# The expert combine of a transformer tower: loads over two queues, four groups of buffers, loop unrolled

## What was changed

The buffers go from two groups to four. Every group and choice has a semaphore of its own in place of one for both choices. SP loads the rows of first choices, and GpSimd, from its own queue, those of second choices; each load waits only until its own half of the group four before is added. DVE waits for the first choices, adds them, then waits for the second choices. All loops of the stage are unrolled in the program, so no address is computed at run time. The stores are as before.

```diff
--- before.py
+++ after.py
@@ -2681,42 +2681,43 @@
 
 def combine_experts(nc, H, gates, y_rows, rows_out, stored):
 
+
+    AHEAD = 4
     with ExitStack() as part:
         pt = Store(nc, part, "combine")
-        y = pt.sb("y", [P, 2, 2, TT, D])
-        loaded = [pt.sem("loaded_even"), pt.sem("loaded_odd")]
+        y = pt.sb("y", [P, AHEAD, 2, TT, D])
+        loaded = [[pt.sem(f"loaded{c}_{n}") for n in range(2)] for c in range(AHEAD)]
         added = pt.sem("added")
         with nc.Block() as block:
 
+            def load(eng, g, n):
+                c = g % AHEAD
+                if g >= AHEAD:
+                    eng.wait_ge(added, (g - AHEAD) * (2 * TT) + (n + 1) * TT)
+                eng.dma_start(y[:, c, n, :, :], y_rows[g * SEQ + n * TOKENS:g * SEQ + n * TOKENS + SEQ, :].rearrange("(k p) d -> p k d", p=P)
+                              ).then_inc(loaded[c][n], 16)
+
             @block.sync
             def _(sp):
-                def load(g, half):
-                    for n in range(2):
-                        sp.dma_start(y[:, half, n, :, :], y_rows[bass.ds(g * SEQ + n * TOKENS, SEQ), :].rearrange("(k p) d -> p k d", p=P)
-                                     ).then_inc(loaded[half], 16)
-
-                load(0, 0)
-                load(1, 1)
-                with sp.Fori(1, GROUPS // 2) as it:
-                    for half in range(2):
-                        g = it * 2 + half
-
-                        sp.wait_ge(added, g * (2 * TT) - 2 * TT)
-                        load(g, half)
+                for g in range(GROUPS):
+                    load(sp, g, 0)
+
+            @block.gpsimd
+            def _(pool):
+                for g in range(GROUPS):
+                    load(pool, g, 1)
 
             @block.vector
             def _(dve):
-                with dve.Fori(0, GROUPS // 2) as it:
-                    for half in range(2):
-                        g = it * 2 + half
-                        dve.wait_ge(loaded[half], it * 32 + 32)
-                        for n in range(2):
-                            if n:
-                                dve.wait_ge(added, g * (2 * TT) + TT)
-                            for k in range(TT):
-                                t = bass.ds(g * TT + k, 1)
-                                dst = H[:, t, :].rearrange("p t d -> p (t d)")
-                                dve.scalar_tensor_tensor(dst, y[:, half, n, k, :], gates[:, n, t], dst, ALU.mult, ALU.add).then_inc(added, 1)
+                for g in range(GROUPS):
+                    c = g % AHEAD
+                    for n in range(2):
+                        dve.wait_ge(loaded[c][n], 16 * (g // AHEAD + 1))
+                        if n:
+                            dve.wait_ge(added, g * (2 * TT) + TT)
+                        for k in range(TT):
+                            t = g * TT + k
+                            dve.scalar_tensor_tensor(H[:, t, :], y[:, c, n, k, :], gates[:, n, t:t + 1], H[:, t, :], ALU.mult, ALU.add).then_inc(added, 1)
 
             @block.scalar
             def _(act):
```

## What the kernel has to compute

```python
def _L1_ffn_ref(hidden_states, ln_gamma, ln_beta, router_w, w1, w2):   # T = 8192 tokens, D = 192
    x = _layernorm(hidden_states, ln_gamma, ln_beta)
    tokens = x.reshape(-1, D)
    probs = jax.nn.softmax(tokens @ router_w, axis=-1)
    topw, topi = jax.lax.top_k(probs, TOP_K)                            # TOP_K = 2
    topw = topw / jnp.sum(topw, axis=-1, keepdims=True)
    gates = gates.at[jnp.arange(T)[:, None], topi].set(topw)
    h = jax.nn.silu(jnp.einsum('td,edf->etf', tokens, w1))
    y = jnp.einsum('etf,efd->etd', h, w2)
    return residual + jnp.einsum('te,etd->td', gates, y)
...
h = h + _L1_ffn_ref(_layernorm(h, axis=-1), ...)
return h
```

## The kernel as it stood

| | |
|---|---|
| median of 3 runs | 4899.47 us (4895.44 to 4900.32) |
| the profiled execution | 4889.2 us |
| its span | 4887.2 us |
| busy PE / DVE / ACT / POOL | 83% / 59% / 44% / 22% of the span |
| first load of the last stage issued | 4812.25 us |
| last add of the stage starts | 4883.79 us |

### Profiler output for the unedited kernel

One profiled execution on the slowest core, in us unless ns is written; L12 is line 12 of the kernel. 1 busy time (PEld: TensorE's weight loads), 2 busy tenths in 40 slices (PEclk: granted clock), 3 DMA queues, 4 the chain that ended last, 5 costly groups with the idle time before them and its releaser, 6 DMA issues. The chain is left out here.

```text
span 4887.2 us, 75424 instructions
## 1 busy us (share of the span) xinstructions
PE 4069.6 (83%) x21066; PEld 2084.3 (43%) x21066; DVE 2877.0 (59%) x5216; ACT 2142.8 (44%) x4504; POOL 1086.9 (22%) x1330
## 2 busy tenths in 40 slices
PE   4669999996699999876888879799999547999992
PEld 3323333342223333342366646444444325777772
DVE  3978888747888888445244423177777766111114
ACT  2536666624366666442266612166565320222220
POOL 6730000005500000011022200022222211444440
PEclk8879999998799999995599989899999868999996
DMA  6642222203622222000011110154444111555556
GB/s 86 181 123 78 77 78 78 61 0 113 179 62 78 78 78 78 9 5 2 2 26 26 26 36 0 29 103 83 86 83 83 35 42 53 171 168 168 167 168 189
DMA packets 464504, 389.55 MB, mean 80 GB/s; under 512 B 67454, under 2 KB 420913, under 8 KB 464369
## 3 DMA queue, kind: packets, MB, share of 16 engines
q1 hardware_dynamic: 439024, 346.98, 26.8%
q0 software_dynamic: 16896, 34.63, 3.2%
q10 hardware_dynamic: 8448, 6.29, 0.4%
HBM read 282.70 MB, written 103.83 MB: 79 GB/s over the span
## 5 line engine op out<-in xcount | busy, mean ns | idle before, releaser
L798 DVE TENSOR_REDUCE att_neg_max<-att_s_ps 128x1 f32<-128x512 f32 x1536 | 994.8, 685 | 197.6 <-PE att_s_ps L612 190.5
L740 ACT ACTIVATE att_probs<-att_st_ps 128x1024 f32<-128x1024 f32 x768 | 749.8, 1016 | 406.6 <-PE att_st_ps L675 406.5
L612 PE MATMUL att_s_ps<-main_H 96*128 96x512 bf16 x1536 | 556.3, 395 | 100.7 <-DVE att_neg_max L798 62.4
L675 PE MATMUL att_st_ps<-main_H 99*128 99x512 bf16 x1536 | 460.4, 382 | 13.3 <-issue 6.5
L656 PE MATMUL att_o_ps<-att_probs,att_v_sb 128*32 128x512 f32 x3072 | 410.8, 607 | 1.4 <-ACT att_probs L740 1.4
L612 PEld LDWEIGHTS att_s_ps<-main_H 96*128 96x128 bf16 x1536 | 132.9, 97 | 614.0 <-DVE att_neg_max L798 509.8
L2599 PE MATMUL slots_out_ps<-slots_w,slots_hid 128*128 128x192 f32 x1728 | 292.7, 326 | 0.0
L2658 DVE TENSOR_SCALAR slots_xT<-slots_turned_ps,slots_affine 128x256 f32<-128x256 f32 x144 | 71.7, 539 | 374.9 <-PE slots_turned_ps L2572 374.9
L773 POOL CAST att_max_parts<-att_neg_max 128x16 bf16<-128x16 f32 x96 | 18.8, 196 | 1216.2 <-DVE att_neg_max L798 1216.2
L2599 PEld LDWEIGHTS slots_out_ps<-slots_w,slots_hid 128*128 128x128 f32 x1728 | 279.1, 190 | 0.3 <-issue 0.3
L915 PE MATMUL dense_out_ps<-dense_staged,tok_wf 128*128 128x512 f32 x576 | 251.4, 599 | 16.0 <-ACT dense_staged L902 16.0
(11 more groups left out here) (319 smaller groups left out, 7173.4 us busy)
## 6 DMA issues: line engine op xcount, KB each, us to landing
slots_w<-in_L_ffn_w_dram SPq DMA_DIRECT2D x72, 576.0 KB, 4.2
main_H<-q_parts SPq DMA_DIRECT2D x576, 64.0 KB, 2.2
main_H<-k_parts SPq DMA_DIRECT2D x576, 64.0 KB, 2.2
sets_v_rep<-v_rows SPq DMA_DIRECT2D x256, 128.0 KB, 4.9
slots_w<-in_L_ffn_w_dram SPq DMA_DIRECT2D x72, 384.0 KB, 4.1
v_rows<-proj_v_sb SPq DMA_DIRECT2D x96, 256.0 KB, 3.2
att_v_sb<-v_rows SPq DMA_DIRECT2D x96, 256.0 KB, 2.8
q_parts<-main_H SPq DMA_DIRECT2D x96, 192.0 KB, 2.3
```

The lines of the kernel that those rows point to most:

```text
L612: pe.matmul(s_ps[:, m % 2, :], q_sb[0:96, s, h, P * q:P * q + P], k_sb[0:96, s, h, :], start=True, stop=True).then_inc(s_done, 1)
L675: last = pe.matmul(st_ps[:, h, :], k_sb[0:ROWS, s, h, P * t:P * t + P], q_sb[0:ROWS, s, h, :], start=True, stop=True)
L740: act.activation(probs[:, t % 2, 2 * half:2 * half + 2, :], st_ps[:, 2 * half:2 * half + 2, :], ACT.Exp, scale=SCALE).then_inc(exp_done, 1)
L798: dve.tensor_reduce(neg_max[:, s % 2, h, q:q + 1], s_ps[:, m % 2, :], AX.X, ALU.max, negate=True).then_inc(s_read, 1)
```

## On the chip

The edit hardly moved the run time (-0.42%).

| | before | after |
|---|---|---|
| median, 6 runs each | 4896.47 us (4893.06 to 4900.32) | 4876.61 us (4871.5 to 4881.36) |
| ratio after / before | | 0.9958 (0.9945 to 0.9971) |
| the profiled execution / its span | 4889.2 / 4887.2 us | 4877.0 / 4875.0 us |
| last stage: first load issued, to the end of the span | 4812.25 to 4887.2: 75.0 us | 4819.74 to 4875.0: 55.3 us |

The kernel is 19.9 us (0.42%) faster. The two profiled executions differ by only 12.2 us, because the work ahead of the last stage, the same in both, ended 7.5 us later in the second one. That place moves from run to run: in the eight executions traced for this study the first load of the last stage was issued between 4810.0 and 4819.7 us, always 9.9 us after GpSimd issued its last scatter.

What follows compares the result with a forecast made beforehand. DVE's floor of 58 us (4.9 us to the first add, 50 us for 16 groups, 3.1 us for the last store) plus 4 us for hindrance put the last stage at 62 us, 13 us less: 4886.5 us from 4899.5, range 4879 to 4902.

Steps and rivals of the forecast that it cites:

- lockstep of load and add: Last stage: loads and adds alternate, DMA falling from 365 to 371 to 142 to 204 GB/s; filled gaps save 13 us.
- the term for DVE: Last stage: first add after 4.9 us, 16 groups of 3.1 us, last store 3.1 us; at least 58 us.
- floor of the bytes: Last stage: 18.9 MB of loads and stores at 370 GB/s take 51 us, after about 2 us of start.
- allowance of 4 us for mutual hindrance: Last stage: the two close floors hinder each other, so 62 us was forecast instead of 58 us.
- full rate: Last stage: the DMA engines move 370 GB/s, as in the full stretches of the kernel before.
- The rival that did not come: Last stage: GpSimd needs 3.9 us per load, stage 73 us, no gain; chances: within 0.2% 0.30, slower 0.13.

## Review

### Why the prediction was wrong in size

**The outcome and its cause.** The kernel became 19.9 us faster (4896.5 to 4876.6 us), where 13 us and a time of 4886.5 us, not less than 4879 us, had been forecast. Of the 9.9 us between forecast and result, 3.0 us are the starting point, the median of three runs of the kernel before (4899.5 us), which was 4896.5 us with six; the other 6.9 us are the gain, since the last stage was put at 62 us and took 55.3 us. The main cause is the depth of the buffers. With buffers for two groups the loads of a group were issued only when the group two before it had been added, and DVE then waited for them, 19.5 us in the stage behind its first add. Four groups of buffers alone, with one load queue and rolled loops, took the last stage from 75.0 to 58.9 us, 16.1 of the 19.7 us; the whole change with the depth put back to two groups took 68.0 us, so that 12.7 us were lost. Those four groups alone gave a ratio of 0.9957, the whole change 0.9958 against its own runs of the kernel before: the 3.6 us between their stages drown in the scatter of the runs.

**Right: where the time would come from.** The prediction read a lockstep of load and add from the chain of waits and from windows of 2 us that change between 371 and 142 to 204 GB/s, and forecast that filled gaps would shorten the stage. DVE's waits for loads behind its first add fell from 19.5 to 2.8 us. One detail of the reading was wrong: it took a DMA of 4.7 us that starts at 4832.5 us for half of a pair of groups issued together, whose own adds free the buffers. It is the second load of one group, and what had let it go were the adds of the group two before, which ended at 4831.8 us.

**Wrong: the term for DVE.** The forecast's sum took 58 us as DVE's floor, the least time that DVE's work allows the stage: first add after 4.9 us, 16 groups of 3.1 us, 3.1 us for the last store. Measured were 3.45 us, 16 x 2.83 = 45.3 us and 3.1 us, together 51.9 us, so the term was 6 us too large. Four things are in it. The first add now needs the rows of first choices only, one load in place of two (1.4 us less). The pause of 0.15 us between two runs of four adds was counted twice a group, though it occurs once: 1.41 + 0.15 + 1.41 = 2.97 us, not 3.1 (about 2.4 us in 16 groups). Where the loads are ahead, adds run on over the end of a group, 8 of them in 2.72 us and not 2 x 1.41 us: with four groups of buffers alone a group took 2.87 to 2.88 us, the pause still in it (about 1.5 us in 16 groups). And with the loops unrolled as well it took 2.83 us (0.7 us in 16 groups). The loops unrolled alone left the kernel's time as it was, with a ratio of 1.0 (0.999 to 1.0009), as DVE then waited longer for loads.

**Wrong: which floor binds.** The prediction had a second floor, of the bytes: 51 us for 18.9 MB at 370 GB/s, after 2 us of start. It let the larger floor, DVE's, bind and added 4 us because the two lay close. With the adds cut to half their width, 12.3 us less work on DVE, the stage still took 54.4 us against 55.3. So DMA binds, and DVE costs 0.9 us on top of it (one execution of each). The floor of the bytes lacked its tail: the last store takes 3.1 us after the last add, with nothing beside it. 2 + 51 + 3.1 = 56 us would have given a gain of 19 us, and is what one load queue measured, 56.5 us with full and 56.9 us with cut adds. That this sum fits to a microsecond is in part luck: its 51 us already hold the bytes of that store, about 1 us at 370 GB/s, and with one load queue the rate stayed below 340 GB/s for the first 12 us of the stage. The allowance of 4 us for mutual hindrance was an allowance on the wrong floor; with buffers for four groups the two streams overlap almost wholly.

**Not forecast: the rate of the DMA engines.** 370 GB/s was taken as the full rate whatever queue carries the bytes. With the second choices on GpSimd's queue it was 382 to 385 GB/s. That is worth 1.2 us with full adds (56.5 against 55.3 us) and 2.5 us with cut adds (56.9 against 54.4 us), by one execution of each. Why the rate is higher is not shown. The packets of GpSimd's queue are larger, 3.5 KB against 0.74 KB for the same rows of 768 bytes, and the same bytes took 29.9% instead of 35.3% of the DMA engines' time; but with buffers for two groups they took more, 33.3% against 29.3%. Whether the kind of queue matters or only that there is one more is open too, as no run loads over two queues of the same kind.

**The rival that did not come.** The prediction feared that GpSimd would need 3.9 us or more to write the descriptors of a load of 512 rows, as an indirect DMA of 128 rows had kept it 0.97 us, which would have left no gain. The direct load of 512 rows kept it 0.75 us, 12.1 us for all 16. An issue on SP took 0.36 us in the same kernel, so GpSimd is the dearer issuer there, but neither is near the length of the stage. The Trainium skill, page "DMA: Bandwidth & Descriptors", section "Issuing engines are not separate DMA queues", states that DMAs of all issuing engines run on the same 16 DMA engines, and that issuing from several at once saves only the time that the issue takes on the sequencer. The trace agrees on the first half and in the main, since a second load queue gave 1.2 us of 19.7; but the second queue changed the rate too, by 3 to 4%, and the stage with cut adds became 2.5 us shorter. A saving of issue time does not account for that: with four groups of buffers alone, one queue gave the same 371 GB/s, while SP's issues behind the first 8 us took 0.39 us in the median and SP waited 16.4 us for adds. (With all loads on SP, waits by halves and unrolled loops, the trace gives an issue 1.33 us in the median, up to 2.06 us, at 370 GB/s; how much of that is waiting it does not show.) On the second half the measurement decides for this case.

**Left open.** With four groups of buffers, waits by halves and unrolled loops gave 2.4 us together (58.9 to 56.5 us with one load queue) and the second queue 1.2 us. With two groups of buffers, halves, second queue and unrolling gave 7.0 us together (75.0 to 68.0 us), though unrolling alone gave nothing; how much belongs to each of the others was not measured.

### What to carry to other kernels

When a stage alternates between load and work, each side at its full rate in turn, compute both floors from start to last store, and try more buffers first: here 16 of 20 us came from doubling them, and the stage ended 3 us above the floor of the bytes (58.9 against 56 us). Look at small savings on the working engine only after the loads are ahead, for in a lockstep they can turn into waiting, as here. Where a gain is not far above the scatter of whole runs (here the start of the stage moved by 10 us), compare the length of the stage in the traces, not the spans.

### What the runs showed of the hardware

- Loads of 512 rows of 768 bytes from HBM went at a flat 369 to 371 GB/s together with the stores when all loads came from SP's queue, in three kernels with buffers for four groups, and at 382 to 385 GB/s when half of them came from GpSimd's, in two. The Trainium skill, page "DMA: Bandwidth & Descriptors", section "Issuing engine by pattern", calls DMAs issued from SyncE and ScalarE generally faster than those of GpSimd. In the changed kernel that holds for the issue (0.36 us against 0.75 us), not for the time of the DMA engines (35.3% against 29.9% of the stage) nor for the median time from issue to landing (10.3 us against 6.4 us). With buffers for two groups it holds for the time of the DMA engines (29.3% against 33.3%), and the landing times are alike (6.1 us and 6.2 us).
- A direct DMA of 512 rows occupied GpSimd for 0.75 us, less than the 0.97 us of an indirect one of 128 rows, so the cost of one form could not be scaled to the other by rows.
- An add of 128 x 96 took 0.312 us where one of 128 x 192 took 0.414 us by their mean durations: half the elements were three quarters of the time.
